# Linear attention: the context is multiplied with the output weights before the queries

### Which function is being tuned?

```python
t = t + _L2_attn_ref(_ln_t(t), L2_attn_Wqkv, L2_attn_Wout, L2_attn_bout)

def _L2_attn_ref(x, Wqkv, Wout, bout):
    qkv = jnp.einsum('bld,od->bol', x, Wqkv).reshape(B, 3, H, C, L)
    q, k, v = (qkv[:, 0], qkv[:, 1], qkv[:, 2])
    k = jax.nn.softmax(k, axis=-1)      # over the tokens of an image
    q = jax.nn.softmax(q, axis=-2)      # over the channels of a head
    context = jnp.einsum('bhdn,bhen->bhde', k, v)
    out = jnp.einsum('bhde,bhdn->bhen', context, q).reshape(B, H * C, L)
    return jnp.einsum('bcl,dc->bld', out, Wout) + bout
```

### What was edited?

The context keeps the other orientation (values times keys), is masked to the heads in one VectorE instruction, and is multiplied with the output weights into the free half of its PSUM bank (`fold_out`). ScalarE copies that product out with the keys' inverse sums as its scale (`scale_folded`, tick 33, where `copy_o` stood at 41). `project_out` multiplies the turned queries with the product. `heads_out`, `copy_o` and the tile `oT` are gone. Several waits change with this.

```diff
@@ def invert_sums(q), VectorE
                     dve.wait_ge(k_exped, q + 1)
+                    if q > 0:
+                        dve.wait_ge(folded_ready, q)
                     nc.vector.reciprocal(k_rsum[:], k_sum[:]).then_inc(k_inverted, 1)
@@ def finish_context(q), VectorE
-                    dve.wait_ge(k_inverted, q + 1)
-                    if q > 0:
-                        dve.wait_ge(o_made, q)
+                    if q > 0:
+                        dve.wait_ge(out_folded, q)
                     dve.wait_ge(context_made, q + 1)
-                    for p in range(2):
-                        last = nc.vector.scalar_tensor_tensor(context[:, p, :], tile(bank_o, p), k_rsum[:, p:p + 1],
-                                                              keep.heads_mask[:], ALU.mult, ALU.mult)
-                    last.then_inc(context_ready, 1)
+                    nc.vector.tensor_tensor(context[:], bank_o[:, 0:2 * P].rearrange("p (i c) -> p i c", c=P),
+                                            keep.heads_mask[:].unsqueeze(1).to_broadcast([P, 2, P]), ALU.mult)\
+                        .then_inc(context_ready, 1)
@@ def exp_k(q), ScalarE
-                        act.wait_ge(context_ready, q)
+                        act.wait_ge(k_inverted, q)
@@ def queries_turned(q), ScalarE
-                        act.wait_ge(o_made, q)
+                        act.wait_ge(y_ready, q)
                     nc.scalar.activation(qT[:], bank_turned[:], ACT.Copy).then_inc(qT_ready, 1)

-                def copy_o(q):
-                    act.wait_ge(o_made, q + 1)
+                def scale_folded(q):
+                    act.wait_ge(k_inverted, q + 1)
+                    act.wait_ge(out_folded, q + 1)
                     if q > 0:
                         act.wait_ge(y_ready, q)
-                    nc.scalar.activation(oT[:], bank_o[:], ACT.Copy).then_inc(oT_ready, 1)
+                    for p in range(2):
+                        last = nc.scalar.activation(folded[:, p, :], tile(bank_o, 2 + p), ACT.Copy,
+                                                    scale=k_rsum[:, p:p + 1])
+                    last.then_inc(folded_ready, 1)
@@ the loop of ScalarE
                     for q in due(g, 32):
                         queries_turned(q)
-                    for q in due(g, 41):
-                        copy_o(q)
+                    for q in due(g, 33):
+                        scale_folded(q)
@@ def make_context(q), TensorE
-                        pe.wait_ge(oT_ready, q)
+                        pe.wait_ge(folded_ready, q)
...
-                            last = nc.tensor.matmul(tile(bank_o, p), tile(kT, p * IMG_TILES + j),
-                                                    tile(v, p * IMG_TILES + j), start=j == 0, stop=j == IMG_TILES - 1)
+                            last = nc.tensor.matmul(tile(bank_o, p), tile(v, p * IMG_TILES + j),
+                                                    tile(kT, p * IMG_TILES + j), start=j == 0, stop=j == IMG_TILES - 1)
@@ TensorE; project_out stays at tick 31, fold_out takes the place of heads_out at 25
-                def heads_out(q):
-                    pe.wait_ge(qT_ready, q + 1)
+                def fold_out(q):
                     pe.wait_ge(context_ready, q + 1)
                     for p in range(2):
-                        cols = slice(p * PIXELS, (p + 1) * PIXELS)
-                        last = nc.tensor.matmul(bank_o[:, cols], context[:, p, :], qT[:, cols], start=True, stop=True)
-                    last.then_inc(o_made, 1)
+                        last = nc.tensor.matmul(tile(bank_o, 2 + p), context[:, p, :], wo[:], start=True, stop=True)
+                    last.then_inc(out_folded, 1)

                 def project_out(q):
-                    pe.wait_ge(oT_ready, q + 1)
+                    pe.wait_ge(qT_ready, q + 1)
+                    pe.wait_ge(folded_ready, q + 1)
                     if q > 0:
                         pe.wait_ge(t_done, q)
                     for j in range(PAIR_TILES):
-                        last = nc.tensor.matmul(tile(bank_y, j), tile(oT, j), wo[:], start=True, stop=True)
+                        last = nc.tensor.matmul(tile(bank_y, j), tile(qT, j), folded[:, j // IMG_TILES, :], start=True,
+                                                stop=True)
                     last.then_inc(y_ready, 1)
```

More of the change, by code:

```diff
@@ L1270, in linear_attention_stage @@
         context = mem.sb("l_context", [P, 2, P])
-        oT = mem.sb("l_oT", [P, PAIR_COLS])
+        folded = mem.sb("l_folded", [P, 2, P])
         bank_x, bank_k, bank_q, bank_v, bank_turned, bank_o, bank_y, bank_r = (
@@ L1287, in linear_attention_stage @@
         context_made, k_inverted, context_ready = sem("context_made"), sem("k_inverted"), sem("context_ready")
-        o_made, oT_ready, y_ready, t_done = sem("o_made"), sem("oT_ready"), sem("y_ready"), sem("t_done")
+        out_folded, folded_ready, y_ready, t_done = sem("out_folded"), sem("folded_ready"), sem("y_ready"), sem("t_done")
         ticks = range(0, SPAN * PAIRS + 80)
@@ L1641, in _ @@
                     for q in due(g, 25):
-                        heads_out(q)
+                        fold_out(q)
                     for q in due(g, 31):
```

### What did one profiled run look like?

The page is one execution under the profiler, slowest core; times in us unless marked ns, Lnnn a source line. Parts: engine busy times, 40 slices in busy tenths (PEclk is TensorE's granted clock), DMA queues, the critical chain, the costliest instruction groups (busy, mean ns, idle before and its releaser), DMA issues. The chain is left out here.

```text
span 914.8 us, 19380 instructions
## 1 busy us (share of the span) xinstructions
PE 689.2 (75%) x5483; PEld 576.0 (63%) x5484; DVE 538.7 (59%) x1826; ACT 500.0 (55%) x1090; POOL 396.3 (43%) x519
## 2 busy tenths in 40 slices
PE   0647999998747778529993699999998215999963
PEld 0325677766535667419992478877787215999962
DVE  4787788887326787425553577787675221444436
ACT  2632667677625666417761155566566204788846
POOL 4045444431022556425665221155434642888860
PEclk9857999999959898759997699999999656999995
DMA  5033333343035000012213655555542131333319
GB/s 147 0 89 96 101 95 96 97 107 85 2 106 126 18 18 25 24 52 77 69 52 75 148 164 148 142 161 146 150 123 60 38 78 45 96 92 92 92 57 264
DMA packets 111944, 83.61 MB, mean 91 GB/s; under 512 B 23168, under 2 KB 106240, under 8 KB 111872
## 3 DMA queue, kind: packets, MB, share of 16 engines
q1 hardware_dynamic: 103232, 67.72, 28.3%
q0 software_dynamic: 6912, 14.22, 4.8%
q10 hardware_dynamic: 1728, 0.79, 0.4%
HBM read 28.61 MB, written 19.47 MB: 53 GB/s over the span
## 5 line engine op out<-in xcount | busy, mean ns | idle before, releaser
L915 ACT ACTIVATE a_probs<-a_keyed 128x512 f32<-128x512 f32 (+1 forms) x256 | 137.4, 542 | 115.4 <-PE a_keyed L1098 113.3
L2212 POOL DMA_INDIRECT m_y_rows<-m_b_y_now,m_b_answer_at x120 | 117.2, 977 | 57.8 <-issue 46.8
L1078 PE MATMUL a_score<-k_split,q_split 128*128 128x256 f32 (+1 forms) x512 | 137.3, 352 | 2.0 <-DVE a_peak L747 1.8
L2296 PE MATMUL m_b_h<-m_b_xT,m_b_w_now 128*128 128x128 f32 x960 | 130.6, 281 | 0.7 <-ACT m_b_w_now L2238 0.6
L2296 PEld LDWEIGHTS m_b_h<-m_b_xT,m_b_w_now 128*128 128x128 f32 x960 | 120.2, 197 | 1.6 <-issue 1.5
L1098 PE MATMUL a_keyed<-q_split,k_split 128*128 128x256 f32 (+1 forms) x512 | 112.1, 302 | 0.5 <-ACT a_probs L915 0.5
L1861 POOL DMA_INDIRECT m_x_rows<-m_r_rows,m_r_row_to x96 | 94.1, 981 | 41.2 <-issue 22.6
L1078 PEld LDWEIGHTS a_score<-k_split,q_split 128*128 128x128 f32 x512 | 88.1, 197 | 27.8 <-issue 17.4
L747 DVE TENSOR_REDUCE a_peak<-a_score 128x2 f32<-128x512 f32 x128 | 86.2, 685 | 20.4 <-PE a_score L1078 20.0
L747 DVE TENSOR_REDUCE a_chunk_peak<-a_score 128x3 f32<-128x384 f32 x128 | 70.7, 554 | 39.5 <-PE a_score L1078 37.2
L2304 PE MATMUL m_b_y<-m_w_down,m_b_hidT 128*128 x640 | 91.0, 276 | 0.4 <-DVE m_b_y_now L2268 0.3
(11 more groups left out here) (288 smaller groups left out, 1409.1 us busy)
## 6 DMA issues: line engine op xcount, KB each, us to landing
q_split<-a_q_high SPq DMA_DIRECT2D x64, 128.0 KB, 2.4
k_split<-a_k_high SPq DMA_DIRECT2D x64, 128.0 KB, 2.5
q_split<-a_q_low SPq DMA_DIRECT2D x64, 128.0 KB, 2.5
k_split<-a_k_low SPq DMA_DIRECT2D x64, 128.0 KB, 2.4
m_b_x_now<-m_x_rows SPq DMA_DIRECT2D x120, 64.5 KB, 1.8
m_found<-m_y_rows SPq DMA_DIRECT2D x8, 512.0 KB, 7.3
a_probs<-in_x SPq DMA_DIRECT2D x4, 512.0 KB, 5.9
m_w_in<-in_L_ffn_W SPq DMA_DIRECT2D x1, 2048.0 KB
```

The source lines that it names most:

```text
L915: nc.scalar.activation(probs[:, n % HEADS, 0:width], keyed_bank[n % 2][:, 0:width], ACT.Exp, scale=DH ** -0.5).then_inc(probs_ready, 1)
L1078: last = nc.tensor.matmul(bank[:, start:stop], split[0][:, buffer, h, tile * P:(tile + 1) * P], split[1][:, buffer, h, 0:keys], start=not ...
L2212: pool.indirect_dma_start(out=y_rows, out_offset=bass.IndirectOffsetOnAxis(ap=answer_at[i][:], axis=0), in_=y_now[i][:], in_offset=None)\
L2296: last = nc.tensor.matmul(bank_h[i % 2][:, cols], w_now[i % STAGED][:, cols], xT[i][:], start=True, stop=True)
```

### How long did it take before?

| what | before |
|---|---|
| median of 3 runs | 922.3 us (920.26 to 924.35) |
| profiled execution: its time, its span | 916.58 us, 914.8 us |
| PE, PEld busy | 689.2 us (75%), 576.0 us (63%) |
| DVE, ACT, POOL busy | 538.7 us (59%), 500.0 us (55%), 396.3 us (43%) |

### What was predicted before the run?

No engine is full; a chain through normalization, transposes, projection, addition and keys' peaks sets about 13.6 us a pair. Six pairs pay 10.8 us, the first 0.8, the last gains 0.3: 11.3 us more, 933.5 us, between 928 and 940.

### Faster or slower?

New time over old: 1.0189, so slower.

The changed kernel takes 939.22 us (938.61 to 942.05, 4 runs) against 922.47 us of the kernel before (920.26 to 924.35, 4 runs, one more than in the table before): 16.75 us more, a ratio of 1.0189 with a 95% interval of 1.0163 to 1.0215. It is slower, inside the range that was forecast and above its likeliest value of 933.5 us.

What follows compares the result with a forecast made beforehand.

Steps and rivals of the forecast that it cites:

- The main cause: ScalarE's order: new copy ahead of the normalization waits for a product behind the logits; normalization starts some 1.9 us later.
- The late normalization: Next pair's normalization on ScalarE, about 1.9 us late, perhaps 0.1 absorbed: six pairs pay 1.8 us, the first 0.8.
- The slack in the normalization: Way to the other side: unseen slack, only VectorE's 0.24 us wait goes away, seven times; about 920.6 us, no own chance.
- Removed work on TensorE: TensorE's 1.11 us of queries times context becomes a half-width product of about 0.66 us; no gain summed for steady turns.
- the clock: TensorE's clock: a little more idle time may lower it; no size given, left to the range.
- The last pair: Last of 8 pairs: delays no normalization and gains about 0.3 us.

### Why was the prediction right in its cause and short in its sum?

The prediction was slower, 933.5 us, between 928 and 940; measured were 939.22 us against 922.47 us.

**The main cause was as foretold.** The new copy on ScalarE stands ahead of the next pair's normalization and waits for a TensorE product that is issued behind the router's logits. ScalarE takes its steps in order, so the normalization, which was ready, waits behind the copy: in most pairs it starts about 2.2 us after the logits' start instead of 0.60. With the new algebra and the copy put back behind the normalization, the kernel took 920.55 us against 920.71 us; with the old algebra and only the copy moved ahead, 939.49 us. With the changed kernel's product issued ahead of the logits, so that the copy waits for it 0.31 us at most, it took 924.49 us.

The Trainium skill, "PSUM — Partial Sum Buffer", section "Engine vs sequencer instructions", says that ScalarE's queue is strictly first in, first out and that matmuls start and complete in program order. The changed kernel's trace agrees: in one pair the normalization's shift was written by 326.36 us and ScalarE was idle from 328.37 to 329.58, yet the normalization began at 330.09, behind the copy.

**The late normalization was sized well.** A turn of the pipeline runs from one pair's keys' peak on VectorE to the next one's, seven turns in all. The prediction had 1.8 us for each of six pairs and 0.8 for the first, 11.6 us. In the traces, the seven stretches from a keys' peak to the next normalization grew from 55.15 to 66.17 us, by 11.0 (by 10.5 against the trace of the kernel with the copy put back). The slack in the normalization that the prediction named as the strongest way to the other side isn't there: VectorE's wait for the projection didn't go away but grew, in six turns from 1.8 to 20.2 us.

**Removed work on TensorE was worth nothing, as the sum had it.** The product is 0.69 us instead of 1.11 us of queries times context, foretold as 0.66. With the copy behind the normalization no engine waits for either in the steady turns, and the new algebra alone left the time unchanged (920.55 us, ratio 0.9995).

**The step that failed is the clock.** "A little more TensorE idle time may lower its clock" was left to the range and out of the sum. In the traces it is the second largest term: behind the late normalization, the transposes and the projections of five of seven pairs run at the lower level (granted 0.50 instead of 1.00; 1.12 and 1.92 us instead of 0.66 and 1.16), on the chain that sets the turn, and the seven stretches from the transposes to the next keys' peak grew from 26.18 to 31.97 us, by 5.8. The trace of before is of a quick execution, so 5.8 is the upper figure: in the trace with the copy put back, which lies near the median of before, the seven stretches take 28.45 us, as two of them are slow too, and the growth against that is 3.5 us. The range held the 939.22 us with 0.8 us to spare, but its room for the clock had no size worked out, and that it sufficed was in part luck. The Trainium skill, "TensorE: Matmul & The Clock Gate", section "What's actually happening", has a gate that sets TensorE's clock by how busy it has been recently; here a stretch of some 2.3 us without a matmul stood ahead of all five slow transposes, but ahead of the two quick ones as well. That the gap lowered the clock is not shown: with seven more matmuls a pair in the gap the transposes came back to 0.62 us, but the half clock moved to the logits and the product ahead, and the time stayed at 937.55 us.

**The last pair lost where it was to gain.** It was to gain 0.3 us, as it delays no normalization. From its keys' peak to its addition it took 13.45 us instead of 11.69 (384.67 to 398.12, 366.10 to 377.79), as logits, product and projection ran at the half clock (granted 0.50; 1.85, 1.20 and 2.05 us; before, the logits 1.20 and the projection 1.16). With the copy put back they took 1.29, 0.69 and 1.13 us and the stretch 11.47 us: a small gain, 0.2 us, is there with these matmuls quick.

### What carries over to other kernels?

Fewer operations don't help where nobody waits for them, but a moved instruction can hurt at once: on an engine that runs in order, ask of each moved step what it waits for, when that is ready, and what stands behind it that was ready earlier. Here one tick number was worth the whole loss, 16.75 us, and the cheaper algebra gained nothing that showed. When such a wait opens a gap on TensorE, the matmuls behind it may run at half of their clock, as in most pairs here: count them in the sum.

### What was unexpected of the hardware?

The same gap was followed by either clock. In the changed kernel five pairs have some 2.3 us without a matmul ahead of their transposes and take 1.11 or 1.12 us for them (as at 331.78, behind 2.29 us). Two others have the same 2.29 us, as in the row below of its timeline (start us, us, engine, line, work, and in brackets the idle time ahead of it), and take 0.66 us:

```profile
299.47 0.66 PE L1559 MATMUL l_bank_x<-ident,l_xh 128*128 128x128 f32 x4 [2.29 <-ACT l_xh L1477]
```

And matmuls in the gap didn't keep TensorE at its full clock through the turn: in the kernel with seven more matmuls a pair, the transposes and the projection came back to 0.62 and 1.06 us, but the logits ahead went from 1.03 us in most pairs of the change to 1.85, and the time stayed (937.55 us). Before the change, too, every turn from 303 us on has a stretch at the half clock: it lies on the router's and the queries' transposes (1.08 and 1.06 us at 317.25 and 318.12, granted 0.50, where the pair at 290.62 took 0.63 and 0.60, granted 1.00). And with the copy put back behind the normalization, one turn of 15.64 us had its logits, product, transposes and projection at the granted clock 0.50, with no late normalization. What decides the place of that stretch was not found.
